# Addition, layer norm, keys and values ahead of the shared-key attention as one stage over groups of four row tiles

### What is the reference?

```python
def _layernorm(x, axis=-1, eps=1e-05):
    m = jnp.mean(x, axis=axis, keepdims=True)
    v = jnp.var(x, axis=axis, keepdims=True)
    return (x - m) / jnp.sqrt(v + eps)
...
    x = x + _L0_ffn_ref(_layernorm(x, axis=-1), ...)
    x = x + _L1_attn_ref(_layernorm(x, axis=-1), ...)
...
    def _L1_attn_ref(x, Wq, bq, Wk, bk, Wv, bv, Wo, bo):
        D_MODEL, H, DK, DV = (128, 16, 64, 64)
        q = (x @ Wq + bq).reshape(B, S, H, DK)
        k = x @ Wk + bk
        v = x @ Wv + bv
        scores = jnp.einsum('bshd,btd->bhst', q, k) / np.sqrt(DK).astype(x.dtype)
        w = jax.nn.softmax(scores, axis=-1)
        out = jnp.einsum('bhst,btd->bshd', w, v).reshape(B, S, H * DV)
        return out @ Wo + bo
```

### What was edited?

`add_stage` is removed, `layernorm_stage` is no longer called here, and `shared_weights_stage` does all of it for four groups of four tiles. DVE adds, takes the statistics and normalises, with the normalisation of a group placed after the next group's statistics; PE turns a group and then projects keys and values of the group before; ACT takes the turned rows out of PSUM and makes the keys' three parts from PSUM, where DVE made two of them from a copy in SBUF; DVE takes only the rest of the split. GpSimd fills `k_uh`, computes the inverse deviations and then adds `bo` by groups. `wait` and the constants are as in the kernel before; `const` holds `eps`, `minus_half` and `ident`. The body of the removed functions is shown above.

```diff
@@ -1616,78 +1616,143 @@
-def shared_weights_stage(nc, ps, stage, x, xnT, bo, wkd, bkd, bks, wv, bv, k_hl, k_uh, V):
...
+def shared_weights_stage(nc, ps, stage, x, y, xnT, const, bo, wkd, bkd, bks, wv, bv, k_hl, k_uh, V):
+    TURN_BANK, K_BANK, V_BANK = 0, 2, 4
+        def sb(name, shape, dt):
+            return ctx.enter_context(nc.sbuf_tensor(f"{stage}_{name}", shape, dt))
+        stats, mv = sb("stats", [P, NT, 6], F32), sb("mv", [P, NT, 2], F32)
+        veps, rstd = sb("veps", [P, NT], F32), sb("rstd", [P, NT], F32)
+        xn = sb("xn", [P, NT, C], F32)
+        kf = [sb(f"kf{n}", [P, QG * P], F32) for n in range(2)]
+        x_added, stats_done, mv_done, veps_done = sem("x_added"), sem("stats_done"), sem("mv_done"), sem("veps_done")
+        rstd_done, xn_done, turned, xnT_out = sem("rstd_done"), sem("xn_done"), sem("turned"), sem("xnT_out")
+        padded, bo_added, k_ready, k_out, k_low = sem("padded"), sem("bo_added"), sem("k_ready"), sem("k_out"), sem("k_low")
+        def rows(g):
+            return slice(QG * g, QG * g + QG)
+            def add(g):
+                nc.vector.tensor_tensor(x[:, rows(g)], x[:, rows(g)], y[:, rows(g)], ALU.add).then_inc(x_added, 1)
+            def statistics(g):
+                dve.wait_ge(x_added, g + 1)
+                for t in range(QG * g, QG * g + QG):
+                    nc.vector.bn_stats(stats[:, t, :], x[:, t, :]).then_inc(stats_done, 1)
+                for t in range(QG * g, QG * g + QG):
+                    dve.wait_ge(stats_done, t + 1)
+                    nc.vector.bn_aggr(mv[:, t, :], stats[:, t, :]).then_inc(mv_done, 1)
+            def normed(g):
+                dve.wait_ge(rstd_done, g + 1)
+                dve.wait_ge(mv_done, QG * g + QG)
+                for t in range(QG * g, QG * g + QG):
+                    nc.vector.tensor_scalar(xn[:, t, :], x[:, t, :], mv[:, t, 0:1], rstd[:, t:t + 1], ALU.subtract, ALU.mult).then_inc(xn_done, 1)
+            def low(g):
+                cols = slice(g * QG * P, (g + 1) * QG * P)
+                dve.wait_ge(k_out, 3 * g + 3)
+                nc.vector.tensor_tensor(k_hl[HD:P, cols], kf[g % 2][HD:P], k_uh[HD:P, cols], ALU.subtract).then_inc(k_low, 1)
+            def values(n):
+                nc.vector.tensor_tensor(V[:, 8 * n:8 * n + 8, :], ps[:, V_BANK + n, :].rearrange("p (t e) -> p t e", e=HD),
+            for g in range(GROUPS):
+                add(g)
+                statistics(g)
+                if g > 0:
+                    normed(g - 1)
+            normed(GROUPS - 1)
+            low(0)
+            low(1)
+            values(0)
+            low(2)
+            low(3)
+            values(1)
+            dve.wait_ge(k_low, GROUPS)
+            for n, (place, value) in enumerate(fillings):
+                pool.memset(place, value).then_inc(padded, 1)
+            for g in range(GROUPS):
+                cols = rows(g)
+                pool.wait_ge(mv_done, QG * g + QG)
+                pool.tensor_tensor(veps[:, cols], mv[:, cols, 1], const["eps"][:].to_broadcast([P, QG]), ALU.add).then_inc(veps_done, 1)
+                pool.wait_ge(veps_done, g + 1)
+                pool.tensor_tensor(rstd[:, cols], veps[:, cols], const["minus_half"][:].to_broadcast([P, QG]), ALU.pow).then_inc(rstd_done, 1)
+            for g in range(GROUPS):
+                pool.wait_ge(xn_done, QG * g + QG)
+                pool.tensor_tensor(x[:, rows(g)], x[:, rows(g)], bo[:].unsqueeze(1).to_broadcast([P, QG, C]), ALU.add).then_inc(bo_added, 1)
+            pool.wait_ge(bo_added, GROUPS)
+        @block.tensor
+        def _(pe):
+            def turn(g):
+                pe.wait_ge(xn_done, QG * g + QG)
+                wait(pe, xnT_out, g - 1)
+                for i in range(QG):
+                    mm = nc.tensor.transpose(ps[:, TURN_BANK + g % 2, i * P:(i + 1) * P], xn[:, QG * g + i, :], const["ident"][:])
+                mm.then_inc(turned, 1)
+            def keys(g):
+                pe.wait_ge(xnT_out, g + 1)
+                wait(pe, k_out, 3 * (g - 1))
+                nc.tensor.matmul(ps[:, K_BANK + g % 2, :], wkd[:].rearrange("p a e -> p (a e)"), xnT[:, g * QG * P:(g + 1) * QG * P],
+                                 start=True, stop=True).then_inc(k_ready, 1)
+            def values(g):
+                for t in range(QG * g, QG * g + QG):
+                    mm = nc.tensor.matmul(ps[:, V_BANK + t // 8, t % 8 * HD:(t % 8 + 1) * HD], xnT[:, t * P:(t + 1) * P], wv[:],
+                                          start=True, stop=True)
+                if g % 2 == 1:
+                    mm.then_inc(v_ready, 1)
+            for g in range(GROUPS):
+                turn(g)
+                if g > 0:
+                    keys(g - 1)
+                    values(g - 1)
+            keys(GROUPS - 1)
+            values(GROUPS - 1)
+        @block.scalar
+        def _(act):
+            def turned_out(g):
+                act.wait_ge(turned, g + 1)
+                nc.scalar.activation(xnT[:, g * QG * P:(g + 1) * QG * P], ps[:, TURN_BANK + g % 2, :], ACT.Copy).then_inc(xnT_out, 1)
+            def keys_out(g):
+                bank, cols = ps[:, K_BANK + g % 2, :], slice(g * QG * P, (g + 1) * QG * P)
+                act.wait_ge(k_ready, g + 1)
+                act.wait_ge(padded, 2)
+                wait(act, k_low, g - 1)
+                nc.scalar.activation(k_uh[HD:P, cols], bank[HD:P], ACT.Identity, bias=bks[HD:P], scale=HD ** -0.5).then_inc(k_out, 1)
+                nc.scalar.activation(kf[g % 2][HD:P], bank[HD:P], ACT.Identity, bias=bks[HD:P], scale=HD ** -0.5).then_inc(k_out, 1)
+                nc.scalar.activation(k_hl[0:HD, cols], bank[0:HD], ACT.Identity, bias=bks[0:HD], scale=HD ** -0.5).then_inc(k_out, 1)
+            nc.scalar.activation(bks[:], bkd[:], ACT.Copy, scale=HD ** -0.5).then_inc(scaled, 1)
+            act.wait_ge(scaled, 1)
+            for g in range(GROUPS):
+                turned_out(g)
+                if g > 0:
+                    keys_out(g - 1)
+            keys_out(GROUPS - 1)
+            act.wait_ge(k_out, 3 * GROUPS)
-def add_stage(nc, stage, x, y):
...
@@ -2036,17 +2101,11 @@
             with ExitStack() as c0:
                 xf = sb("xf", [P, NT, C], F32, c0)
                 local_stage(nc, "loc", ps, x, xf, const, ins, {"xpos": xpos}, loads=loads1)
-                add_stage(nc, "add", x, xf)
-            with ExitStack() as c0:
                 bks = sb("bks", [P, 1], F32, c0)
                 k_hl, k_uh = sb("k_hl", [P, T], F16, c0), sb("k_uh", [P, T], F16, c0)
                 V = sb("V", [P, NT, HD], F32, c0)
                 xnT = sb("xnT2", [C, T], F32, c0)
-                with ExitStack() as c1:
-                    xn = sb("xn2", [P, NT, C], F32, c1)
-                    layernorm_stage(nc, ps, x, xn, xnT, ident, "ln2")
-                shared_weights_stage(nc, ps, "kv", x, xnT, bo, wkd, bkd, bks, wv, bv, k_hl, k_uh, V)
+                shared_weights_stage(nc, ps, "kv", x, xf, xnT, const, bo, wkd, bkd, bks, wv, bv, k_hl, k_uh, V)
                 shared_attention_stage(nc, "at1", ps, x, xnT, const, wq, bq, WoD1, k_hl, k_uh, V)
```

More of the change, by code:

```diff
@@ L1616, in _ @@
                     pool.tensor_tensor(mine[:], first[:], pT[b][:], ALU.add).then_inc(added["pool"], 1)
-def shared_weights_stage(nc, ps, stage, x, xnT, bo, wkd, bkd, bks, wv, bv, k_hl, k_uh, V):
+def shared_weights_stage(nc, ps, stage, x, y, xnT, const, bo, wkd, bkd, bks, wv, bv, k_hl, k_uh, V):
+    TURN_BANK, K_BANK, V_BANK = 0, 2, 4
     with ExitStack() as ctx:
         sem = Sems(nc, ctx, stage)
-        kf = [ctx.enter_context(nc.sbuf_tensor(f"{stage}_kf{n}", [P, 512], F32)) for n in range(2)]
-        padded, k_ready, kf_ready, hi_ready, k_done = (sem(n) for n in ("padded", "k_ready", "kf_ready", "hi_ready", "k_done"))
+        def sb(name, shape, dt):
[7 more added lines that the diff above has]
+        padded, bo_added, k_ready, k_out, k_low = sem("padded"), sem("bo_added"), sem("k_ready"), sem("k_out"), sem("k_low")
@@ L1650, in _ @@
         @block.vector
         def _(dve):
[L1652 to L1658, removed]
@@ L1659, in _ @@
-            for n in range(2):
+            def add(g):
[7 more added lines that the diff above has]
+                    nc.vector.bn_aggr(mv[:, t, :], stats[:, t, :]).then_inc(mv_done, 1)
@@ L1660, in _ @@
+            def values(n):
                 dve.wait_ge(v_ready, n + 1)
-                nc.vector.tensor_tensor(V[:, 8 * n:8 * n + 8, :], ps[:, 4 + n, :].rearrange("p (t e) -> p t e", e=HD),
+                nc.vector.tensor_tensor(V[:, 8 * n:8 * n + 8, :], ps[:, V_BANK + n, :].rearrange("p (t e) -> p t e", e=HD),
                                         bv[:].unsqueeze(1).to_broadcast([P, 8, HD]), ALU.add).then_inc(v_done, 1)
+            for g in range(GROUPS):
[3 more added lines that the diff above has]
+                    normed(g - 1)
@@ L1663, in _ @@
+            normed(GROUPS - 1)
[5 more added lines that the diff above has]
+            values(1)
```

(8 more changed lines are left out.)

### What does the profiler show before the change?

The page is one execution under the profiler, slowest core; times in us unless marked ns, Lnnn a source line. Parts: engine busy times, 40 slices in busy tenths (PEclk is TensorE's granted clock), DMA queues, the critical chain, the costliest instruction groups (busy, mean ns, idle before and its releaser), DMA issues. The chain is left out here.

```text
span 3121.6 us, 51289 instructions
## 1 busy us (share of the span) xinstructions
PE 2814.0 (90%) x18112; PEld 1340.0 (43%) x18112; DVE 2299.7 (74%) x3127; ACT 1755.9 (56%) x3613; POOL 2076.0 (67%) x1557
## 2 busy tenths in 40 slices
PE   3889988998899868788759999999999999999899
PEld 2444544454444435545523333333333333333476
DVE  4777677766777489579567787777777777777677
ACT  3556665566656558468325555555555555555587
POOL 4788888888888767357236666666666666666442
PEclk8999999999999989899869999999999999999899
DMA  4000000000000031011000000000000000000100
GB/s 89 1 1 1 1 1 1 1 1 1 1 1 1 1 76 32 22 33 32 22 0 1 1 1 1 1 1 1 1 1 1 1 1 1 1 1 1 29 22 21
DMA packets 45826, 31.76 MB, mean 10 GB/s; under 512 B 24654, under 2 KB 38528, under 8 KB 45568
## 3 DMA queue, kind: packets, MB, share of 16 engines
q1 hardware_dynamic: 45568, 28.43, 4.0%
HBM read 17.94 MB, written 1.05 MB: 6 GB/s over the span
## 5 line engine op out<-in xcount | busy, mean ns | idle before, releaser
L1616 POOL TENSOR_TENSOR at_acc_pool<-at_acc_pool,at_pT 128x512 f32<-128x512 f32 x576 | 769.2, 1335 | 384.5 <-ACT at_pT L1489 365.2
L1489 ACT ACTIVATE at_pT<-ps 128x512 f32<-128x512 f32 x1024 | 555.9, 595 | 449.2 <-PE ps L1407 449.2
L627 POOL TENSOR_TENSOR at_acc<-at_acc,at_pT 128x512 f32<-128x512 f32 (+3 forms) x512 | 625.7, 1222 | 144.2 <-ACT at_pT L400 87.4
L1521 DVE TENSOR_REDUCE at_negm<-ps 128x1 f32<-128x2048 f32 x256 | 586.6, 2291 | 138.8 <-PE ps L1388 134.6
L1416 PE MATMUL ps<-at_pT,V 128*64 128x512 f32 x2048 | 495.9, 605 | 0.7 <-ACT at_pT L1489 0.7
L400 ACT ACTIVATE at_pT<-ps 128x512 f32<-128x512 f32 (+3 forms) x640 | 307.3, 533 | 248.1 <-PE ps L241 176.1
L499 DVE TENSOR_REDUCE at_negm<-ps 128x1 f32<-128x128 f32 (+15 forms) x256 | 325.3, 1281 | 106.5 <-PE ps L276 106.4
L1406 PE MATMUL ps<-at_q_hh,k_hl 128*128 128x512 f16 x1024 | 392.3, 383 | 0.6 <-ACT at_pT L1489 0.6
L1407 PE MATMUL ps<-at_q_ml,k_uh 128*128 128x512 f16 x1024 | 389.1, 380 | 0.0
L259 PE MATMUL ps<-at_pT,at_V 128*64 128x512 f32 (+3 forms) x1280 | 284.9, 548 | 0.6 <-ACT at_pT L400 0.6
L274 PE MATMUL ps<-at_k_hh,at_q_hl 128*128 128x512 f16 (+3 forms) x640 | 161.1, 350 | 83.3 <-DVE at_negm L499 82.2
(11 more groups left out here) (252 smaller groups left out, 5648.1 us busy)
## 6 DMA issues: line engine op xcount, KB each, us to landing
loc_vs<-loc_v SPq DMA_DIRECT2D x64, 128.0 KB, 2.3
moe_w<-L_ffn_w SPq DMA_DIRECT2D x16, 256.0 KB, 3.1
loc_wqkv<-L_ffn_wqkv SPq DMA_DIRECT2D x3, 768.0 KB
wo<-L_attn_wo SPq DMA_DIRECT2D x2, 512.0 KB
wq<-L_attn_Wq SPq DMA_DIRECT2D x2, 512.0 KB, 9.0
WoD<-L_attn_Wo SPq DMA_DIRECT2D x2, 512.0 KB, 6.3
out<-x SPq DMA_DIRECT2D x4, 256.0 KB, 2.3
loc_h<-xf SPq DMA_DIRECT2D x8, 127.0 KB
```

Of the source, the lines that this page charges most:

```text
L627: pool.tensor_tensor(mine[:, cols], first[:, cols], pT[(s + kt) % RING][:, cols], ALU.add).then_inc(added, 1)
L1489: nc.scalar.activation(pT[kt % RING][:], ps[:, ST + kt % 2, :], ACT.Exp).then_inc(probs_ready, 1)
L1521: nc.vector.tensor_reduce(negm[u % 2][:, m:m + 1], ps[:, MX:MX + 4, :].rearrange("p b n -> p (b n)"), AX_X, ALU.max, negate=True).then_inc ...
L1616: pool.tensor_tensor(mine[:], first[:], pT[b][:], ALU.add).then_inc(added["pool"], 1)
```

### How fast was the old version?

| what | value |
|---|---|
| device time, median of 3 runs | 3116.86 us (3116.61 to 3124.87) |
| the profiled execution's own time, its span | 3123.32 us, 3121.6 us |
| busy over the span: PE, DVE, ACT, POOL | 90%, 74%, 56%, 67% |
| last instruction of `loc` on DVE ends (start 1568.26, 0.69 long) | 1568.95 us |
| first instructions of `add` | 1570.37 us (POOL), 1570.39 us (DVE) |
| first of `ln2`, first of `kv`, first of `at1` | 1574.41, 1587.31, 1603.76 us |
| PE busy from 1570 to 1590 in stretches of 5 us | 0.00, 0.00, 3.70, 3.41 us |
| granted TensorE clock from 1575 to 1590 | 0.50 |
| granted TensorE clock 1590 to 1595, 1595 to 1600, 1600 to 1605 | 0.79, 0.90, 0.50 |

### What happened to the run time?

About level: a run takes 0.31% less time than it did.

| | before | after |
|---|---|---|
| device time, median of 7 runs | 3118.94 us (3116.33 to 3124.87) | 3108.53 us (3105.84 to 3111.98) |
| ratio, 95% interval | | 0.9969 (0.9958 to 0.9980) |
| profiled execution, its span | 3123.32 us, 3121.6 us | 3111.98 us, 3110.2 us |
| end of the local block's last DVE instruction | 1568.95 us | 1566.63 us |
| first instruction of the shared-key attention | 1603.76 us | 1592.43 us |

The time fell by 10.4 us, with 6 to 13 us inside the interval. The traces put 9.01 us of it into the stretch that the change rewrites. The 1518 us behind it agree within 0.1 us.

What follows compares the result with a forecast made beforehand. The prediction took the 32.4 us stretch as bound by latency, not a busy engine. A DVE chain of 14.4 us plus a 9.6 us tail made 24.0, saving 8.4 us: 3116.9 to 3108.4 us, range 3103.0 to 3113.0.

Steps and rivals of the forecast that it cites:

- The stretch lies between barriers: From `add` to the end of `kv`, 32.4 us, latency-bound between two barriers; 8.4 us saved there goes straight into the time.
- The bias addition holds up a cast: Keys' float16 cast took 4.63 us beside GpSimd's 4.57, against about 0.4 for the others; the change takes it off the path.
- Two barriers of about 0.9 us: In the stretch from `add` to `kv`, two barriers of about 0.9 us are removed.
- Moving two of DVE's three key operations to ACT helps: In making the keys, two of DVE's three operations move to ACT; three ACT evictions in the tail take about 2.1 us.
- The first addition waits for GpSimd's first fill: At the stretch's start, DVE's first add waits about 1.8 us for GpSimd's first fill, as the cast did.
- The last group is normalised 14.4 us in: DVE's chain of first-fill wait, adds, statistics, aggregates, normalisations and semaphore waits ends 14.4 us into the stretch.
- a tail of 9.6 us: After the last normalisation: turning, third group's keys, neighbours' values, last keys, three ACT evictions, last rest and values, 9.6 us.
- the sum of 24.0 us: New path through the stretch: 14.4 us to the last normalisation plus a 9.6 us tail, half a microsecond uncertain for clock.
- The clock of the tail: In the tail, the third group's keys take 1.6 us at the low clock; half a microsecond of the sum is uncertain.
- What could have made it slower: Bias additions block DVE at its last group, 3 us; another GpSimd and DVE rhythm in attention, 18 us: 3129 us; slower 0.04.

### Why was the prediction right, and where it was not?

**The main cause.** What three stages (addition, layer norm, keys and values) did one after the other is now one stage. Counted from the end of the local block ahead of them to the attention's first instruction, the stretch fell from 34.81 to 25.80 us. Two barriers go, and GpSimd's fills and bias addition no longer hold up the making of the keys. One stage that keeps the old order of the phases has 7.50 of the 9.01 us (a stretch of 27.31 against 34.81 us). The largest single item that a run shows was a collision of DVE with GpSimd: with the bias addition left out of the kernel before, one float16 cast of the keys fell from 4.63 to 0.42 us and the stretch by 4.17 us. That much is not the merging as such: placing the bias addition elsewhere in three stages might have won it too, which was not tried. Of the 3.33 us more that one stage in the old order has, 1.84 are the two gaps at the barriers. The order by groups of four tiles, which gives the change its look, is worth 1.4 us (27.31 to 25.94 us, with the bias additions at the same place in both).

Point by point:

- *The stretch lies between barriers, so what it gives goes straight into the time.* Right. It gave 9.01 us, and the part behind it took 1517.84 us before and 1517.77 us after. The forecast had 8.4 us. The measured median fell by 10.4 us, whose interval of 6 to 13 us holds both. That 3108.4 was forecast and 3108.53 measured owes something to luck: the forecast started from 3116.86 us, and with more runs the median of the kernel before rose by 2.1 us, to 3118.94.
- *The bias addition holds up a cast for about 4.2 us and leaves the path.* Right; 4.17 us by the kernel before with the bias addition left out.
- *Two barriers of about 0.9 us.* Right, 0.93 and 0.91 us by the trace of before.
- *Moving two of DVE's three key operations to ACT helps.* Right in direction, but it depends on the rest. Done alone in the kernel with three stages it gave 0.58 us, as the subtractions left to DVE were then held up by the bias addition (3.63 us for two instead of 1.4) and ACT waited for the fills. In the one stage it is worth 1.43 us: with the two casts put back on DVE the stretch was 27.23 against 25.80 us.
- *The first addition waits for GpSimd's first fill, about 1.8 us, as a cast did.* Wrong. The two additions beside the fills took 0.69 and 0.66 us, the two behind them 0.69 and 0.68 us. Here a cast was held by a fill (1.02 against 0.42 us) and an addition of two operands was not. The fills cost something another way: GpSimd computes the first inverse deviation only behind them, and DVE idles 1.39 us. Moving the fills behind the second inverse deviation brought next to nothing (25.67 us, against 25.94 us with only the bias additions moved), because they then held the second group's normalisations, 2.53 instead of 1.08 us.
- *The last group is normalised 14.4 us in, and a tail of 9.6 us hangs on it.* This is the step that failed, though the sum of 24.0 us was near the 23.4 measured from the stage's first instruction to its last. The last group was normalised at 16.2 us (1568.04 to 1584.21), since GpSimd's bias additions held DVE for 4.00 instead of 1.08 us, and only 7.2 us followed. The end did not hang on it: PE had the second group's keys and values until then, and ACT was already on its 6.4 us without a gap. With the bias additions put behind the last normalisation, which then came 2.9 us earlier in the stage, the stretch was 25.94 us, no shorter. Two errors of about 2 us cancelled: a DVE chain thought too fast, and a tail thought to wait for it.
- *The clock of the tail.* The forecast took the third group's keys, behind the last normalisation, at the low clock, 1.6 us. They took 1.02 us (1584.76). The granted clock was 0.50 from 1575 to 1580, 0.71 from 1580 to 1585 and 1.00 from 1585 to 1590, after PE had been busy for all of the five us before, and a group's two key matmuls took 1.91 us at the low level of 1.2 GHz (1577.98) and 1.08 at the high one of 2.4 GHz (1586.45). PE was off the chain by then, so it moved the end little. The low clock counted further ahead, where PE was on the chain: a group's turn, keys and values took 4.21 us there (1577.07 to 1581.28) and 2.19 us at the high level (1584.26 to 1586.45). What a high clock would have saved there no run shows.
- *What could have made it slower: three us lost to bias additions that block DVE at the last normalisation, 18 in another rhythm of the attention.* DVE was held as named, for 2.9 us, and it cost nothing, as PE was not yet free for that group; all that follows the stretch, the attention in it, kept its time within 0.1 us.

The Trainium skill, "SBUF — State Buffer", section "Who interferes with whom", says that a DVE instruction with two SBUF inputs contends with a GpSimd instruction that reads SBUF and not with one that only writes it, while a cast or a `tensor_scalar` in a two-port mode contends with GpSimd altogether. The traces here agree on each count: additions beside a fill 0.69 and 0.66 us, against 0.69 and 0.68 us without one, cast beside fill 1.02 against 0.42, four normalisations (`tensor_scalar`; the trace doesn't show the mode) beside fills 2.53 against 1.08, addition of 1280 elements beside GpSimd's own addition 3.13 us against 2.50 for 2048 elements without it. By that rule the forecast's term of 1.8 us for the first addition is nil, as measured.

### What carries over to other kernels?

Where several short stages stand in a row and no engine is full, count what each stage makes wait and not only the gaps at the barriers: here the two gaps were 1.8 us and one stage in the old order saved 7.5, of which 4.2 also came back when the bias addition alone was left out. Before work is cut into groups, look whether the single stage already has the gain; the grouping added 1.4 us. Place GpSimd's fills and additions by what DVE does at that moment, and judge a change of 0.3% by the stretch in the trace, with whole times only as a check.

### What did the runs show that was not expected?

**The same code ahead of the stretch did not take the same time.** The end of the local block fell between 1556.58 and 1572.30 us over the eight traces, 15.7 us apart, though the code there is the same in all. That is more than the effect of the change, and it is where the 2.3 us between the two traces of the result come from. Part of it seems to go with the kernel: the last row maximum of the first attention started at 1061.6, 1063.3 and 1063.4 us in the traces of the three kernels with three stages, and from 1057.3 to 1058.9 us in those of the five with one. What should link the two wasn't tried and stays open. The medians over ten runs show no extra gain of that size: 3.7 us for the three stages without the bias addition, whose stretch was shorter by 4.17, and 6.4 us for the one stage in the old order, whose stretch was shorter by 7.50.

**Being held goes both ways.** In the run with the fills moved, GpSimd's tiny addition for the deviation took 0.55 us beside a DVE addition that had begun first, and 0.20 us elsewhere.
